# Twelve dummy products behind the first weight transpose, expert sums on TensorE, residual products ahead, in a convolution, Mamba, attention and experts kernel

### What is the reference?

```python
# layer 0
o = silu(depthwise3x3(x . lin1 + b))          # per image
s = o . fc_in
y = mamba2(s, dir 0) + flip(mamba2(flip(s), dir 1))   # scans over 256 tokens
o = batchnorm(y . fc_out)                     # over all images
x = sigmoid(o . conv4 + b) * x + x
# layer 1, t = tokens of x
t = t + causal_attention(layernorm(t))        # one head of 32
h = layernorm(t)
p = top2_renormalised(softmax(h . router + b))        # 8 experts
t = t + sum_k p_k * (h . expert_k + expert_b_k)
```

### What does the change do?

In words, in the order of the diff:

- GpSimd's additions for blocks 0 and 1 go. These blocks are summed on TensorE from all 8 experts; they then wait for `mix_ready` of the first half instead of `summed`.
- The first weight transpose goes to bank 5 as the second does, so it doesn't wait for the second half's residual; the second one waits for the copy of the first. Blocks 1 and 3 are summed in bank 0 instead of 3.
- `mixed(k)` is split: `mixed_head(k)` holds the residual product and then the bias product, `mixed(k)` the sums over the experts. Within a head the residual product goes first, ahead of the wait for the turned weights. The heads of blocks 2 and 3 both go before the sums of block 2.
- Dummy products: two behind the first centring, two behind `experts(1)`, four instead of two ahead of the second router step, twelve behind the first weight transpose, one ahead of the sums of block 2.
- ScalarE's first square goes ahead of the load of the logarithm's table set.
- VectorE's scan 5 goes ahead of the prefix multiply of direction 1.

```diff
--- before.py
+++ after.py
@@ -210,7 +210,7 @@
             "c2sq_ready var2_done l2_ready l2r_ready h2_ready router_done top1_ready gap_ready gexp_ready rank1_ready "
             "best1_ready pick1_ready rest_ready diff_ready is2_ready rank2_ready best2_ready "
             "p2_ready psum2_ready w1_ready wexp_ready pick2_ready either_ready w_ready wt_done "
-            "wt_copied e_done mix_ready summed last_summed mixed fin_ready".split())
+            "wt_copied e_done mix_ready last_summed mixed fin_ready".split())
         S = {n: sem(n) for n in names}
 
         block = ctx.enter_context(nc.Block())
@@ -238,13 +238,13 @@
         e_bank = [bank[1], bank[6], bank[7], bank[2]]
         lin1_bank = [bank[0], bank[3]]
         conv_bank = [bank[1], bank[4]]
-        wt_bank = [bank[3], bank[5]]
+        wt_bank = [bank[5], bank[5]]
         S_BANK = [2, 3, 4, 5, 2, 3, 4, 5]
         ST_BANK = [0, 1, 6, 7, 1, 6, 7, 2]
         O_BANK = [0, 3]
         cen2_bank = bank[4]
         router_bank = [bank[5], bank[0]]
-        mixed_bank = [bank[4], bank[3]]
+        mixed_bank = [bank[4], bank[0]]
         PE_TAPS = [0, 1, 2, 3]
         DVE_TAPS = [4, 5, 6, 7, 8]
         PROJ_ORDER = [0, 2, 3, 1]
@@ -338,10 +338,6 @@
             pool.tensor_scalar(b_half[:, :], packs["conv4_b"], 0.5, None, ALU.mult).then_inc(S["halved"], 1)
             pool.tensor_scalar(x_half[:, :], x4[:, :], 0.5, None, ALU.mult).then_inc(S["halved"], 1)
 
-            for k in range(NC):
-                pool.wait_ge(S["mix_ready"], BQ)
-                pool.tensor_tensor(mix[:, k, 0:E // 2, :, :], mix[:, k, 0:E // 2, :, :], mix[:, k, E // 2:E, :, :], ALU.add)\
-                    .then_inc(S["summed"], 1)
 
 
         @block.scalar
@@ -427,6 +423,11 @@
                 act.activation(s1t[:, d, NC * bh:NC * bh + NC, :, :].rearrange("p k q c -> p (k q c)"), t_part(d, bh),
                                ACT.Copy).then_inc(S["s1t_copied"], 1)
 
+            def square(u):
+                d, bh = u // BH, u % BH
+                act.wait_ge(S["yg_ready"], u + 1)
+                act.activation(ysq[:, d, bh, :], yg[:, d, bh, :], ACT.Square).then_inc(S["ysq_ready"], 1)
+
             def state_copy(d, bh):
                 act.wait_ge(S["h_done"], BH * d + bh + 1)
                 act.activation(hst[:, d, bh, :], h_ps[:, d, bh, :], ACT.Copy).then_inc(S["h_copied"], 1)
@@ -443,12 +444,8 @@
             turn_copy(1, 0)
             turn_copy(1, 1)
             silu(3)
+            square(0)
             act.preload_act_table_set("natural_log_exp_and_others")
-
-            def square(u):
-                d, bh = u // BH, u % BH
-                act.wait_ge(S["yg_ready"], u + 1)
-                act.activation(ysq[:, d, bh, :], yg[:, d, bh, :], ACT.Square).then_inc(S["ysq_ready"], 1)
 
             def rms(u):
 
@@ -459,7 +456,6 @@
                 act.activation(yrs[:, d, bh, :], yln[:, d, bh, :], ACT.Exp, scale=-0.5).then_inc(S["yrs_ready"], 1)
 
             act.wait_ge(S["eps_ready"], 1)
-            square(0)
             state_copy(0, 1)
             rms(0)
             square(1)
@@ -954,30 +950,34 @@
 
             def weights_turned(bh):
                 pe.wait_ge(S["w_ready"], bh + 1)
-                pe.wait_ge(S["t2_ready"], BH)
+                if bh:
+                    pe.wait_ge(S["wt_copied"], 1)
                 pe.transpose(wt_bank[bh][0:NC * BQ * E, 0:Q], wtok[:, bh, :, :], packs["ident"])\
                   .then_inc(S["wt_done"], 1)
 
-            def mixed(k):
+            def mixed_head(k):
 
                 bh = k // NC
                 o = mixed_bank[k % 2][:, 0:Q]
-                pe.wait_ge(S["wt_copied"], bh + 1)
                 pe.wait_ge(S["t2_ready"], bh + 1)
                 pe.wait_ge(S["cen2_ready"], 2)
+                if k == 1:
+                    pe.wait_ge(S["rest_ready"], BH)
                 if k >= 2:
                     pe.wait_ge(S["fin_ready"], k - 1)
+                pe.matmul(o, packs["ident"], t2[:, bh, Q * (k % NC):Q * (k % NC) + Q], start=True, stop=False)
+                pe.wait_ge(S["wt_copied"], bh + 1)
                 r = slice(32 * (k % NC), 32 * (k % NC) + 32)
-                pe.matmul(o, packs["experts_b"][r, :], wtt[r, bh, :], start=True, stop=False)
-                pe.matmul(o, packs["ident"], t2[:, bh, Q * (k % NC):Q * (k % NC) + Q], start=False, stop=False)
-                terms = E // 2
-                if bh == 0:
-                    pe.wait_ge(S["summed"], k + 1)
-                elif k == NBLK - 1:
+                pe.matmul(o, packs["experts_b"][r, :], wtt[r, bh, :], start=False, stop=False)
+
+            def mixed(k):
+
+                o = mixed_bank[k % 2][:, 0:Q]
+                if k == NBLK - 1:
                     pe.wait_ge(S["last_summed"], 1)
                 else:
-                    pe.wait_ge(S["mix_ready"], 2 * BQ)
-                    terms = E
+                    pe.wait_ge(S["mix_ready"], BQ if k < NC else 2 * BQ)
+                terms = E // 2 if k == NBLK - 1 else E
                 for e in range(terms):
                     mm = pe.matmul(o, mix[:, k, e, :, :], packs["ident"], start=False, stop=(e == terms - 1))
                 mm.then_inc(S["mixed"], 1)
@@ -1008,27 +1008,37 @@
             for b in range(BQ, B):
                 less_max(b)
             centre2(0)
+            pe.wait_ge(S["o_n_ready"], 1)
+            keep_warm(2, 0)
             variance2(0)
             attend(1)
             route_bias(0)
             route(0)
             experts(0)
             experts(1)
+            keep_warm(2, 0)
             centre2(1)
             experts(2)
             experts(3)
             variance2(1)
-            keep_warm(2, 3)
+            pe.wait_ge(S["o_n_ready"], 2)
+            keep_warm(4, 3)
             route_bias(1)
             route(1)
             weights_turned(0)
+            keep_warm(12, 3)
             experts(4)
             experts(5)
             experts(6)
             experts(7)
+            mixed_head(0)
             mixed(0)
+            mixed_head(1)
             mixed(1)
             weights_turned(1)
+            mixed_head(2)
+            mixed_head(3)
+            keep_warm(1, 3)
             mixed(2)
             mixed(3)
 
@@ -1169,8 +1179,8 @@
             gated(0)
             scan(4)
             times(3)
+            scan(5)
             prefix(1)
-            scan(5)
             times(4)
             gated(1)
             scan(6)
```

### Where does the old version spend its time?

The page is one execution under the profiler, slowest core; times in us unless marked ns, Lnnn a source line. Parts: engine busy times, 40 slices in busy tenths (PEclk is TensorE's granted clock), DMA queues, the critical chain, the costliest instruction groups (busy, mean ns, idle before and its releaser), DMA issues.

```text
span 96.4 us, 1876 instructions
## 1 busy us (share of the span) xinstructions
PE 84.8 (88%) x709; PEld 56.3 (58%) x709; DVE 59.4 (62%) x149; ACT 40.6 (42%) x93; POOL 22.6 (23%) x33
## 2 busy tenths in 40 slices
PE   5999999993999798987687999997979599998990
PEld 1558676462756363543255768664644476995980
DVE  1329968999894896733544664491188799990000
ACT  5040478989656114255497634237604210102011
POOL 6040007938994039500000000000000009000000
PEclk9999999999999999999999999999999975555599
DMA  1991000000000000000000000000000000010000
GB/s 35 415 408 48 0 0 0 0 0 0 7 3 0 0 7 0 0 7 0 0 3 0 0 7 0 0 0 0 7 0 0 0 0 0 0 31 27 7 27 27
DMA packets 1305, 2.57 MB, mean 27 GB/s; under 512 B 144, under 2 KB 784, under 8 KB 1296
## 3 DMA queue, kind: packets, MB, share of 16 engines
q1 hardware_dynamic: 1152, 2.31, 6.2%
q10 hardware_dynamic: 144, 0.14, 0.5%
HBM read 2.19 MB, written 0.26 MB: 25 GB/s over the span
## 4 chain that ended last, share of the span: by engine, by line
PE 62%; DVE 19%; ACT 10%; issue 6%; DVEq 0%; ACTq 0%
PE banks L982 8%; PE banks L951 6%; DVE lmat L1125 6%; PE banks L573 5%; PE banks L591 4%; DVE pre L1118 4%; PE banks L908 3%; PE banks L972 3%; PE banks L738 3%; PE banks L673 2%; PE banks L971 2%; PE banks L690 2%; PE banks L580 2%; ACT data L507 2%; PE banks L876 2%
## 5 line engine op out<-in xcount | busy, mean ns | idle before, releaser
L343 POOL TENSOR_TENSOR lmat<-lmat 128x512 f32<-128x512 f32 x2 | 2.5, 1265 | 39.7 <-DVE lmat L1344 39.7
L1125 DVE TENSOR_TENSOR_SCAN lmat<-banks,data 128x512 f32<-128x512 f32 x8 | 9.7, 1218 | 0.5 <-PE banks L673 0.5
L573 PE MATMUL banks<-warm 128*128 128x512 bf16 x25 | 8.3, 460 | 1.2 <-DVE warm L1038 1.2
L982 PE MATMUL banks<-pa,lmat 128*128 128x128 f32 x40 | 8.1, 379 | 0.0
L982 PEld LDWEIGHTS banks<-pa,lmat 128*128 128x128 f32 x40 | 7.9, 296 | 0.0
L951 PE MATMUL banks<-pd,h 32*128 32x256 f32 x32 | 7.0, 478 | 0.5 <-DVE lmat L1344 0.5
L540 ACT ACTIVATE fin<-banks 128x128 f32<-128x128 f32 x4 | 1.1, 277 | 13.0 <-PE banks L982 13.0
L297 POOL TENSOR_TENSOR data<-pa,dt_dir 128x512 f32<-128x512 f32 x4 | 4.0, 1039 | 8.7 <-DVE dt_dir L1101 8.7
L951 PEld LDWEIGHTS banks<-pd,h 32*128 32x128 f32 x32 | 4.7, 220 | 1.9 <-issue 1.5
L1344 DVE TENSOR_TENSOR lmat<-banks,wtok 128x256 f32<-128x256 f32 (+1 forms) x12 | 5.5, 506 | 0.2
L1131 DVE TENSOR_TENSOR mmat<-banks,lmat 128x512 f32<-128x512 f32 x8 | 5.4, 669 | 0.0
(11 more groups left out here) (201 smaller groups left out, 193.7 us busy)
## 6 DMA issues: line engine op xcount, KB each, us to landing
pc<-in_pc SPq DMA_DIRECT2D x1, 962.5 KB, 5.8
pb<-in_pb SPq DMA_DIRECT2D x1, 446.0 KB, 3.8
pd<-in_pd SPq DMA_DIRECT2D x1, 336.0 KB, 6.2
x<-in_x SPq DMA_DIRECT2D x1, 256.0 KB, 3.0
out<-fin SPq DMA_DIRECT2D x4, 64.0 KB, 1.6
pa<-in_pa ACTq DMA_DIRECT2D x1, 133.5 KB, 3.2
```

The lines of the kernel that those rows point to most:

```text
L573: pe.matmul(bank[scratch][:, :], warm[:, 0:P], warm[:, :], start=True, stop=True)
L982: mm = pe.matmul(o, mix[:, k, e, :, :], packs["ident"], start=False, stop=(e == terms - 1))
L1125: dve.tensor_tensor_scan(lmat[:, i, :], dab_bank, data1[:, i, :, :].rearrange("p q t -> p (q t)"), 0.0, ALU.mult, ALU.add).then_inc(S["sca ...
```

### What were the times without the change?

| | |
|---|---|
| median of three runs | 99.15 us |
| the three runs | 97.97, 99.15, 99.50 us |
| the profiled execution | 98.21 us, span 96.4 us |
| mean granted clock of TensorE | 0.929 of full |
| TensorE, products | 84.8 us busy (88%), 709 instructions |
| VectorE | 59.4 us busy (62%) |
| ScalarE | 40.6 us busy (42%) |
| GpSimd | 22.6 us busy (23%) |

### Faster or slower?

Faster: a run takes 5.0% less time than it did.

The changed kernel takes 93.41 us in the median of five executions (93.22 to 94.22), the kernel before 98.54 in the median of five on the same chip (97.97 to 99.50). The ratio is 0.950, with a 95% interval from 0.943 to 0.957: 5% faster, where 94.1 us was forecast. The profiled execution took 94.22 us over a span of 92.4.

What follows compares the result with a forecast made beforehand. TensorE was taken to bound the tail, with 13.65 us at half clock. The tail's -3.32 and the scan order's -0.74 sum to -4.06, taking 98.21 to 94.1 us; range 92.8 to 96.5, 14 in 100 outside.

Steps and rivals of the forecast that it cites:

- The clock: TensorE's tail: twelve dense dummies make the stretch after 74 us the busiest, so the clock stays at full speed.
- the fall at 78.15: Kernel before, near the end: TensorE's clock drops to half level at 78.15 us and returns at 91.80, 13.65 us.
- the first rival: Tail after 76 us: the clock falls all the same, dummies and extra sums at half speed, 100.7 us; 7 in 100.
- The twelve's own cost: Behind the first weight transpose: twelve dummies take 2.58 us, 1.92 of it pure delay if nothing comes of them.
- The expert products: Second half's expert products on TensorE: 16 at 0.134 us, 2.14 us at full speed.
- The sums: Blocks 0 and 1, moved from GpSimd to TensorE: 16 more products, 1.72 us at full speed, 3.44 at half.
- VectorE's gain of 1.76: VectorE's compares no longer slowed by GpSimd's additions: 1.76 us back, costed at nothing because TensorE arrives later.
- The heads: Bias and residual products of a block in the tail, four products: 0.74 us at full speed.
- The early part: Scan 5 ahead of the prefix multiply: -0.74 us, bounds 0 and 1.53; ScalarE's early square: cost and gain nothing.
- the third rival: Only the tail pays: scan 5's order gives nothing (94.9 us) or the square brings two 1.28 us loads (94.5); 14 in 100.
- The 95.5: ScalarE's early square: by a 2.7 us switch budget, two switches put the state copy near 34.3, the time near 95.5.
- The small dummies: Eight other dummies at three TensorE waits of 0.6, 0.6 and 0.7 us: they fit; 0.215 us for one that does not.

Runs made afterwards that it cites:

- e1: The changed kernel without its twelve dummies behind the first weight transpose; median 97.52 us over eleven executions.
- e2: The kernel before with only the twelve dummies added, into bank 5; 92.88 us, ratio 0.947 to the kernel before.
- e11: The kernel before plus the twelve dummies, the scan order and the early square, nothing else; 91.14, 95.41, 96.04 and 95.99 us.
- e12: e9 without the six small dummies ahead of the twelve; 91.04, 91.14, 91.27 and 95.39 us.
- e7: The changed kernel with its twelve dummies on 32 of the 128 rows; 99.25 us (97.36 to 99.78).
- e4: The changed kernel with six dummies instead of twelve behind the first weight transpose; 95.33 us (94.41 to 95.59).
- e10: e9 with nine dummies instead of twelve; 91.45 us, ratio 0.925 to the kernel before.
- e3: The changed kernel with GpSimd's half sums of blocks 0 and 1 put back; 91.85 us, ratio 0.937.
- e8: The changed kernel with block 0's bias product ahead of its residual product again; tail 14.27 us, 0.61 less than the changed kernel.
- e6: The changed kernel with the first square behind the table load again; 3x3 products to first weight transpose 68.48 us, against 68.32.
- e9: The changed kernel with GpSimd's half sums back, block 0's bias product first, no dummy ahead of block 2; 91.46 us, ratio 0.924.

### Why was the prediction right?

From profile to profile the forecast was -4.06 us and the measured -3.99 (98.21 to 94.22). That the two profiled executions have the same start (A 6.83 and 6.82) is luck: A differs by up to 1.2 us between traces. The median is 0.7 lower than forecast; the likely reason, argued and not traced, is that most executions leave the slow start sooner than the profiled one did.

- **The clock.** The step that carried the forecast was right: the fall at 78.15 is gone, and e1 shows that without the twelve dummies it is back in eleven of eleven executions. They can do it alone (e2), but not reliably (e11, e12). The argument was half right. I gave as reasons that they are dense and that they leave no hole; e7 leaves no hole either and the clock falls. The full-array dummies hold it, the same number on 32 rows does not; my note that expert products use 32 of the 128 rows, written down for the first rival, was the better lead. The rule on brief idling between groups (the Trainium skill, "TensorE: Matmul & The Clock Gate", second failure mode), named beside the first rival, doesn't explain e7: TensorE was without a hole from 74 us until its clock fell. In e4 TensorE idled 0.15 us between 77 and 78, 3 us ahead of the fall; whether that mattered is open.
- **The twelve's own cost.** 2.58 us was forecast, 2.69 measured. I counted 1.92 as pure delay and noted that the fourth bank covers part; e10 measures that cover: 0.64 us.
- **The expert products.** Forecast 2.14, measured 1.74. The price of 0.134 came from two expert products in a row; with four in a row, each on other rows, an instruction costs 0.109. Why was not tried.
- **The sums.** Forecast 1.72 us for the move to TensorE, 1.79 by e3. But each instruction costs 0.118 in the changed kernel and not 0.1075, so blocks 0 and 1 took 0.34 us more than forecast. That VectorE's gain of 1.76 is worth nothing was right: e3 has it taken back and is faster.
- **The heads.** I took the bias and residual products at 0.74 in either order, and they measure 0.83 and 0.73. The sum is nearly right, but I missed a loss inside the change: with the bias product first, as before, block 0's runs among the expert products, and the order of the change costs 0.61 (e8).
- **The early part.** Forecast 0.74 for the scans and 0 for the square; 0.75 and 0.16. I had called the square's gain nothing; it is that TensorE's mean product no longer comes just behind its input (e6). No load stands between the silu before and the square: the one load comes behind it. So the third rival's two loads did not occur. For a switch the Trainium skill, "ScalarE: Activation LUTs", "What ACT_TABLE_LOAD costs", gives 2.7 us, the load and a wait of about as long behind it. The trace has the load, 1.28 us, and not the wait: the next copy starts at 30.12, 0.02 us behind it. The 95.5 that I put beside that rule doesn't follow either: a state copy 3.1 us late, counted as the 0.4 us of the third rival was, gives 97.2.
- **The small dummies.** I costed them at nothing, which e12 confirms, and gave them no use. That was wrong in kind, if not in the sum: in e11 and e12, which lack them, half of the executions dipped. Which of the three groups matters was not tried.

The total fits better than its parts, and that is luck as well. In the tail, measured less forecast, the expert products were 0.40 us cheaper and the way from the second transpose to its bias product 0.10. Against that the sums of blocks 0 and 1 were 0.34 dearer, the heads 0.08, the dummies with the start 0.06, and the stretch behind 0.21. So the tail came out 0.19 us longer than forecast (14.88 against 14.69), and the early part gave back 0.15.

### What carries over to other kernels?

When the clock falls in a tail that TensorE bounds, price every product at both levels first: here twelve dummies of 2.7 us bought 4 us and more, and everything else in the change together lost 1.3 us where the clock held. Once the clock is held, look again at what was moved along with it: work put on the engine that bounds (the sums, 1.79 us) and a product taken out of its overlap (0.61 us) were losses inside a gain. Count executions, not only traces, where a clock may dip: e11's trace shows the clock at full speed throughout, and three of its four executions were 4 to 5 us longer. Small dummies in holes of 0.6 us cost nothing here, and with them and nine or twelve large ones none of 24 executions dipped.

### What did the runs show of the hardware?

- Twelve dummies of 128 rows held the clock behind 75 us (five of five executions of the changed kernel), twelve of 32 rows did not (none of four), though TensorE had no hole in the second case either (e7).
- Where the clock fell, it stayed at half for 13.65 us in three traces (before, e1, e7) and for 3.4 us in one (e4).
- A product on 32 rows started among products on other rows and cost next to nothing there; behind a residual product on 128 rows it cost 0.41 us (80.10 to 80.51 in the changed kernel), and the order as a whole 0.61 (e8).
- The first products of an execution run at half the speed (0.42 us for a dummy instead of 0.22) for a time that differs between executions, while the clock column reads full: the 3x3 products began at 5.83 to 7.04 us in the fourteen traces, a spread of 1.2 us. The six executions of e9 spread by as much (90.58 to 91.78).
- A VectorE compare with two SBUF inputs, issued while GpSimd added, ended 0.1 us behind the end of GpSimd's running instruction (before, e3); a reduction with one input was not slowed.
- ScalarE's square ran under the table set loaded for silu with no load of its own: the one load of 1.28 us stands behind it, and the next instruction starts 0.02 us after the load.
